# A feed-forward's waits by chunk, its down-projection weights loaded and centred earlier, and its last normalisation on two engines

## The edit

1. A down chunk waits for the four blocks of `hmid` that it reads, and not for the last block of the phase.
2. The first four weight chunks of each down-projection are loaded one at a time in the blocks 36 to 39 of gate and up, and not together at block 43. In the second phase the first two are centred ahead of block 43 and not behind it.
3. In the first down-projection the six loads for the next gate and up (three blocks) are issued in pairs at the chunks 28, 32 and 36, and not all at chunk 34.
4. In the second down-projection the last eight centrings (chunks 36 to 43) alternate on VectorE with the eight statistics operations of the third output quarter, each centring first; before, they stood behind all eight.
5. The last token tile is normalised in four quarters: two on VectorE and two on ScalarE, whose bias (minus mean times reciprocal deviation) one more small VectorE operation computes; before, all four were on VectorE.

```diff
@@ -804,7 +804,7 @@
                 hsl, pb[bu][:, :], sut[:, hb:hb + 1], silt[s][:, :], ALU.mult, ALU.mult),
                 tu, bfree[bg], t_sgu, t_wo_done if p == 0 else t_dn[(0, 4 * NCK - 1)])
         t_gu[(p, hb)] = t1
-        t_h[p] = bfree[bu]
+        t_h[(p, hb)] = bfree[bu]
         if hb + 3 < NHB:
             load_gu(p, hb + 3, t1)
         if (p, hb + 2) in t_gul and (p, hb + 2) not in t_guw:
@@ -857,7 +857,7 @@
         for k in range(4 * NCK):
             e4, ck = k // NCK, k % NCK
             for ti in range(8):
-                t1 = down_mm(0, k, ti, ck == 0, ck == NCK - 1, t_h[0],
+                t1 = down_mm(0, k, ti, ck == 0, ck == NCK - 1, t_h[(0, 4 * ck + 3)],
                              bfree.get(ti) if ck == 0 else None)
                 if ck == NCK - 1:
                     s = nv[0] % 8
@@ -928,10 +928,17 @@
             t3 = rstd_of(sl, t_st[ti])
             n = 4 if ti == 7 else 1
             w = D // n
+            if n > 1:
+                t5 = op("dve", lambda e: e.scalar_tensor_tensor(
+                    sl["sq"], sl["mean"], -1.0, sl["rstd"], ALU.mult, ALU.mult), t3)
             for q in range(n):
                 part = v[:, q * w:(q + 1) * w]
-                t4 = op("dve", lambda e, part=part: e.tensor_scalar(
-                    part, part, sl["mean"], sl["rstd"], ALU.subtract, ALU.mult), t3)
+                if q % 2 == 0:
+                    t4 = op("dve", lambda e, part=part: e.tensor_scalar(
+                        part, part, sl["mean"], sl["rstd"], ALU.subtract, ALU.mult), t3)
+                else:
+                    t4 = op("act", lambda e, part=part: e.activation(
+                        part, part, AF.Identity, scale=sl["rstd"], bias=sl["sq"]), t5)
                 dma(("sp", "act")[q % 2], s_out[(ti + q) % 2],
                     out_dram[(8 + ti) * 128:(9 + ti) * 128, q * w:(q + 1) * w], part, t4)
 
@@ -939,7 +946,7 @@
         for k in range(3 * NCK + 1):
             e4, ck = k // NCK, k % NCK
             for ti in range(8):
-                t1 = down_mm(1, k, ti, ck == 0, ck == NCK - 1, t_h[1],
+                t1 = down_mm(1, k, ti, ck == 0, ck == NCK - 1, t_h[(1, 4 * ck + 3)],
                              bfree.get(ti) if ck == 0 else None)
                 if ck == NCK - 1:
                     evac(e4, ti, t1)
@@ -947,10 +954,10 @@
             if ck == 1 and e4 > 0:
                 for ti in range(8):
                     stats(e4 - 1, ti)
+        late = list(range(3 * NCK + 3, 4 * NCK))
         for ti in range(8):
+            center_wd(1, late.pop(0))
             stats(2, ti)
-        for k in range(3 * NCK + 3, 4 * NCK):
-            center_wd(1, k)
         for ti in range(8):
             for k in range(3 * NCK + 1, 4 * NCK):
                 t1 = down_mm(1, k, ti, False, k == 4 * NCK - 1)
@@ -963,18 +970,17 @@
             for b in range(4):
                 transpose_quarter(NT - 1, b)
             t_sd[0] = dma("sp", s_sd, sd_bc[:, :], sd_in[:, :], t_n2free[NT - 1], t_n2free[NT - 2])
+        if NHB - 8 <= hb < NHB - 4:
+            load_wd(0, hb - NHB + 8, t_r2[NT - 1], t_r2[NT - 2])
         if hb == NHB - 1:
-            for k in range(4):
-                load_wd(0, k, t_r2[NT - 1], t_r2[NT - 2])
             center_wd(0, 0)
             center_wd(0, 1)
 
     gate_up(0, hook_a)
 
     def hook_d(k):
-        if k == 4 * NCK - 10:
-            for hb in range(3):
-                load_gu(1, hb, t_gu[(0, NHB - 1)])
+        if k in (4 * NCK - 16, 4 * NCK - 12, 4 * NCK - 8):
+            load_gu(1, (k - 4 * NCK + 16) // 4, t_gu[(0, NHB - 1)])
         if k == 4 * NCK - 3:
             center_gu(1, 0)
             center_gu(1, 1)
@@ -989,15 +995,15 @@
             ln3_tile(ti)
             if ti + 2 < 8:
                 ln3_load(ti + 2)
+        if NHB - 8 <= hb < NHB - 4:
+            load_wd(1, hb - NHB + 8, t_dn[(0, 4 * NCK - 1)])
         if hb == NHB - 1:
-            for k in range(4):
-                load_wd(1, k, t_dn[(0, 4 * NCK - 1)])
+            center_wd(1, 0)
+            center_wd(1, 1)
 
     gate_up(1, hook_b)
     for k in range(4, 10):
         load_wd(1, k, t_gu[(1, NHB - 1)])
-    center_wd(1, 0)
-    center_wd(1, 1)
     down_b()
 
     Q.wait("sp", *[s.tok for s in s_out])
```

## The program it belongs to

```python
def _qlinear(x, wq, scale):
    W = (wq.astype(jnp.float32) - 128.0) * scale[:, None]
    return jnp.einsum('bsd,hd->bsh', x, W)

# x: 8 x 2048 x 2048, hidden size 5632
x = _layernorm(x + attention(x, ...))
h = jax.nn.silu(_qlinear(x, wq_gate, s_gate)) * _qlinear(x, wq_up, s_up)
x = _layernorm(x + _qlinear(h, wq_down, s_down))
```

## The kernel as it stood

| what | us |
|---|---|
| median of three executions | 3033.59 |
| fastest of them | 3030.71 |
| the profiled execution's own time | 3030.48 |
| span of its slowest core (core 1), the one that the profile shows | 3028.9 |
| span of its other cores (0, 2 to 7) | 3017.3, 3024.9, 3022.4, 3019.5, 3025.9, 3020.2, 3027.9 |
| TensorE busy (matmul) on core 1 | 2943.5 (97%) |
| VectorE busy | 1112.9 (37%) |
| ScalarE busy | 603.1 (20%) |
| GpSimd busy | 213.3 (7%) |
| mean granted TensorE clock on core 1 (full speed is 1) | 0.994 |

### Profiler output for the unedited kernel

How to read it: one execution, slowest core, us unless ns; L and a number is a source line. 1 busy time by engine, 2 the same in 40 slices (tenths; PEclk the granted TensorE clock), 3 DMA queues, 4 the chain that set the end, 5 groups by cost and what they waited for, 6 DMA issues and landing times.

```text
span 3028.9 us, 43253 instructions; the slowest of 8 cores (3017.3 to 3028.9 us)
## 1 busy us (share of the span) xinstructions
PE 2943.5 (97%) x16928; PEld 1517.8 (50%) x16928; DVE 1112.9 (37%) x2185; ACT 603.1 (20%) x1364; POOL 213.3 (7%) x349
## 2 busy tenths in 40 slices
PE   4899999999999999999999999999999999999998
PEld 2566666666665444444444444444444444444443
DVE  5645555555556564112121211111222333212224
ACT  4434444444444111000000000000111111100000
POOL 0000000000000000000000000010000000012220
PEclk9999999999999999999999999999999999999999
DMA  7132413223214563434343435565655555448442
GB/s 200 69 57 46 74 33 68 52 41 64 54 25 150 170 205 112 84 70 84 70 83 70 82 65 104 104 109 143 132 115 122 113 123 126 97 103 189 77 77 112
DMA packets 93944, 293.54 MB, mean 97 GB/s; under 512 B 9008, under 2 KB 33840, under 8 KB 82480
## 3 DMA queue, kind: packets, MB, share of 16 engines
q0 software_dynamic: 46224, 172.05, 33.5%
q1 hardware_dynamic: 46656, 118.02, 11.1%
q10 hardware_dynamic: 864, 0.70, 0.1%
HBM read 412.45 MB, written 50.33 MB: 153 GB/s over the span
## 4 chain that ended last, share of the span: by engine, by line
PE 95%; DVE 1%; DMA 1%; ACT 1%; issue 1%; POOL 0%; DVEq 0%; ACTq 0%; SPq 0%; POOLq 0%
PE pb L789 40%; PE pb L836 19%; PE pb L341 14%; PE pb L372 7%; PE pb L725 7%; PE pb L453 2%; PE pb L472 2%; PE pb L419 1%; ACT xnfmt L313 1%; DMA wdt<-wd 1%; DVE smt L272 1%; PE pb L394 0%; PE pb L707 0%; PE pb L302 0%; DMA xt<-x 0%
## 5 line engine op out<-in xcount | busy, mean ns | idle before, releaser
L789 PE MATMUL pb<-xn2t,wgt 128*128 128x512 bf16 x2816 | 636.5, 379 | 0.0
L789 PE MATMUL pb<-xn2t,wut 128*128 128x512 bf16 x2816 | 636.5, 379 | 0.0
L341 PE MATMUL pb<-xnfmt,wqkt 128*128 128x512 bf16 x2048 | 537.2, 382 | 10.5 <-ACT kgt L364 5.8
L803 DVE SCALAR_TENSOR_TENSOR hmidt<-pb,sutt,silt 128x512 bf16<-128x512 f32 x176 | 132.2, 751 | 908.0 <-PE pb L789 898.3
L836 PE MATMUL pb<-wdt,hmidt 128*128 128x512 bf16 x2048 | 446.8, 380 | 7.3 <-DVE wdt L686 6.1
L789 PEld LDWEIGHTS pb<-xn2t,wut 128*128 128x128 bf16 x2816 | 275.5, 98 | 332.3
L789 PEld LDWEIGHTS pb<-xn2t,wgt 128*128 128x128 bf16 x2816 | 275.6, 98 | 331.9
L799 ACT ACTIVATE silt<-pb,sgtt 128x512 f32<-128x512 f32 x176 | 119.9, 687 | 1288.8 <-PE pb L789 1288.7
L836 PEld LDWEIGHTS pb<-wdt,hmidt 128*128 128x128 bf16 x2048 | 200.8, 98 | 251.5 <-issue 12.0
L372 PE MATMUL pb<-wvt,xnfmt 128*128 128x256 bf16 x2048 | 269.0, 273 | 0.0
L341 PEld LDWEIGHTS pb<-xnfmt,wqkt 128*128 128x128 bf16 x2048 | 173.8, 98 | 142.0 <-issue 20.7
(11 more groups left out here) (73 smaller groups left out, 1867.0 us busy)
## 6 DMA issues: line engine op xcount, KB each, us to landing
wgt<-wg POOLq DMA_DIRECT2D x88, 512.0 KB, 5.2
wut<-wu POOLq DMA_DIRECT2D x88, 512.0 KB, 7.2
wdt<-wd POOLq DMA_DIRECT2D x64, 512.0 KB, 5.9
xt<-x SPq DMA_DIRECT2D x16, 1024.0 KB, 8.9
v1t<-x SPq DMA_DIRECT2D x16, 1024.0 KB, 5.4
r2sp<-v1t SPq DMA_DIRECT2D x16, 1024.0 KB, 3.9
wdx<-wd POOLq DMA_DIRECT2D x24, 512.0 KB, 5.7
wqkt<-wk POOLq DMA_DIRECT2D x16, 512.0 KB, 8.2
```

The source lines that it names most:

```text
L341: t1 = op("pe", lambda e, dc=dc: e.matmul(pb[bank][:, :], w[:, dc * 128:(dc + 1) * 128], xnfm[:, dc * T + b * 512:dc * T + (b + 1) * 512], ...
L789: ins = e.matmul(pb[bank][:, :], w[gu][:, dc * 128:(dc + 1) * 128], xn2[p][:, dc * 1024 + tc * 512:dc * 1024 + tc * 512 + 512], start=(dc ...
L803: bfree[bu] = sil_free[s] = op("dve", lambda e, bu=bu, s=s, hsl=hsl: e.scalar_tensor_tensor(hsl, pb[bu][:, :], sut[:, hb:hb + 1], silt[s][ ...
```

## On the chip

About level: a run takes 0.4% less time than it did.

The changed kernel takes 3019.05 us (plain median of 8 executions; 3018.84 us is the median of the five that the ratio counts), and the ratio to the kernel before is 0.996, with a 95% interval of 0.9942 to 0.9978: 0.4% faster, which is 12 us of 3033.6 us (7 to 18 us by the interval). That is less than the 14.5 us between 3033.6 and 3019.05 us: of the executions of the kernel before that the ratio counts, which took 3028.35, 3030.71 and 3033.59 us, the forecast started from the longest. Executions in which the cores of one die ran at a lower clock are left out of the ratio; they are why the plain median of eight executions of the kernel before is 3122.72 us.

What follows compares the result with a forecast made beforehand. TensorE was taken to bound the kernel, so only its waits and the clock lost behind them could be won: 0.9 + 1.8 + 4.3 + 2.6 + 2.6 + 1.6 = 13.8 us, from 3033.6 to about 3020 us, range 3009 to 3030.

Steps and rivals of the forecast that it cites:

- the last one of the sum: Whole kernel: core 1's 13.8 us turn 3033.6 into about 3020 us; other cores, up to 11.6 us shorter, gain less.
- The start of the first down-projection: First down-projection's start waits 1.2 us for hmid's last product; waits by chunk win about 0.9 us.
- The 4.3 us wait on a late weight load: First down-projection: load issued behind six others; pairs remove the 4.3 us wait and return 2.6 us of clock.
- The start of the second down-projection: Second down-projection starts 1.8 us late behind a centring; centred a block earlier, this goes.
- The 2.6 us behind the statistics: Second down-projection: centring stands behind eight statistics; alternating makes it ready in time, winning 2.6 us plus 1.6 us of clock.
- The last tile on two engines: Kernel's end: VectorE's part halves, but an added operation and ScalarE's DMA issues stand against it; nothing counted.
- The way in which the time might have ended on the other side: First down-projection: chunk 32's load pair meets third-quarter stores; a new wait of some 8 us, ending at 3040 us.
- The term for the clock: Granted clock falls behind the 4.3 and 2.6 us waits; removing them returns 2.6 + 1.6 us.

## Afterwards

### Why the prediction was right in its terms, and the step of it that failed

The prediction forecast 3020 us, 13.6 us less than before, as a sum of four waits and the clock lost behind two of them, all read on core 1. The kernel took 3019.05 us, 0.996 of before, a gain of 12 us (7 to 18 us by the interval). The main cause of the gain is that TensorE's pauses in the feed-forward went: on core 1 9.9 us of waits became 0.5 us, and the some 4 us of lower clock behind two of them went too, so that its four stages together became 13.7 us shorter. The largest part, somewhat under half, is the first down-projection, which fell on core 1 from 310.8 to 304.3 us and is now the same on all eight cores. With the pairs of loads alone, in the kernel before, it took 303.9 us on every core, and the kernel ran 4.9 us (1.5 to 7.9) faster.

The step that failed is the last one of the sum: core 1's gain was taken off the kernel's time whole, and the time at which the cores leave the attention, which moves from one execution to the next, was put at nothing, without a reason. The time is that of the slowest of eight cores, and who that is changes. Before, core 1 was the slowest because it had the longest pause (4.3 us; core 0 had 1.2 us) and was with core 5 the last to begin the feed-forward (1180.3 and 1180.4 us). In thirteen further executions of the kernel before, the slowest was core 1, 2, 3, 5 or 7. After, the feed-forward takes nearly the same time everywhere, and the order of the cores is nearly that in which they leave the attention: core 6 entered the feed-forward latest, at 1181.8 us, and ended last, at 3016.9 us. From there to its end it took 13.5 us less than core 1 before, but it had begun 1.5 us later, and so the slowest span fell by 12.0 us. Over the cores the gain of the span was 9.4 us in the mean, and 6.8 us on core 0. The timed gain alone, 7 to 18 us, cannot tell 12 from 13.6 us; it is the spans of the two profiled executions that show the step.

That the time came within 1 us of the forecast is in part luck. The forecast started from 3033.6 us, where the executions of the kernel before that the ratio counts have a median of 3030.7 us; the sum taken off that would have given 3017 us, against a measured 3018.84 us. A start 2.9 us too high and a gain 1.9 us too large went against each other.

The terms on core 1:

- The start of the first down-projection. It was said to gain 0.9 us, because the second token tile needs a PSUM bank that the same last product frees. Measured: the stage before it lost 1.4 us, and a new gap appeared at the second tile, whose first matmul starts 1.24 us behind the first tile's, where four matmuls take 0.86 us. So the first down-projection takes 304.3 us, 0.4 us more than with the pairs alone, and 1.0 us is won. Mechanism and size were right.
- The 4.3 us wait on a late weight load, with 2.6 us of clock behind it, 6.9 us in all. Measured: 6.9 us (310.8 to 303.9 us with the pairs alone). The cause given was right as well: with the six loads put together at chunk 24, far from any stores, a weight load took 24.31 us and TensorE waited up to 5.1 us on the four cores read.
- The start of the second down-projection, 1.8 us behind a centring. The stage before it lost 1.9 us. No run undid this part alone.
- The 2.6 us behind the statistics, with 1.6 us of clock. Measured 3.9 us in place of 4.2. That the centring "is ready in time" was not quite so: centring and statistics in turn take 1.20 us a pair where TensorE uses a chunk in 0.86 us, so the last centring still comes 0.2 to 1.1 us late over the cores. With the statistics put back first the wait was 2.6 us on all cores.
- The last tile on two engines was counted as nothing, and it is nothing or slightly less: from the reciprocal to the last quarter it now takes 2.65 us in place of 2.19 us, since ScalarE needs 0.81 us for a quarter and stands still for 0.50 us between its two, in which it issues a DMA.
- The way in which the time might have ended on the other side, a load pair at chunk 32 that meets the stores of the third quarter, did not come: VectorE's longest wait for a down weight load fell from 21.0 to 23.1 us to 10.8 to 11.1 us on cores 0 to 3, and TensorE did not wait.

These measured terms are 1.0 + 6.9 + 1.9 + 3.9 - 0.1 = 13.6 us, against the 13.8 us of the sum. The term for the clock was less certain than it was put. The same 2.6 us wait cost 1.7 us of clock on three of eight cores before, on six of eight with the pairs alone, and on one of the four cores read with the statistics first.

### What to carry to other kernels

Loads for a later stage that are issued in one bunch on the queue that also feeds the present stage delay its next load by the whole bunch: count them against the time from the refill of a buffer to its use (here four buffers gave three chunks of 6.9 us, of which a load could take 19.2 us before TensorE waited), and issue them one or two at a time. A pause of TensorE costs more than its length: in the run with pauses made by VectorE alone 4.2 us cost 6.1 us on each of the four cores read, and 2.6 us cost 2.6 or 4.3 us, so the pauses of a few microseconds are worth taking out first. Before work goes to a second engine at the end of a kernel, add up the second engine's own time for its share with what it must issue between, since the slower of the two sets the end (here 2.65 us in place of 2.19 us). And before a gain read on one core is taken for the kernel's, ask which core will be the slowest afterwards.

### What the runs showed of the hardware

The granted clock behind a pause of TensorE can be half of full speed for a few microseconds. Behind the 4.3 us wait of the kernel before, on core 1:

```profile
2065.20:2068.00 2.80, 2.80 (x7) 0.93 (x8) 0.69 (x1) 0.00 (x0) 0.00 (x0) 0.50 1.05 211
```

That is the lower of TensorE's two levels, 1.2 GHz in place of 2.4 GHz, and within 2065 to 2075 us the mean is 0.74; from 2075 us on it is 1.00 again. The Trainium skill, TensorE: Matmul & The Clock Gate, Part 1 (What's actually happening), says the same: "the default state is throttled, and activity releases the throttle." The trace agrees, with 0.50 right behind the pause and 1.00 later.

The length of the pause alone does not decide whether the clock falls. In the changed kernel with the six loads back at chunk 34 a pause of 2.3 us was followed by a loss of 1.8 us on core 0, and one of 3.6 us by next to none on core 7 (their first down-projections were 308.4 and 308.0 us, against 304.3 us without either). The waits of 1.2 and 1.8 us before the two down-projections never cost clock.

Cores with the same program and the same six loads waited between 0.9 and 5.1 us, as the load behind the six took 20.2 to 24.3 us. What makes one core's loads slower than another's, no run here shows.

ScalarE's pass over a quarter (128x512 f32, with scale and bias by partition) took 0.81 us, while VectorE did two in 1.00 us. The Trainium skill, ScalarE: Activation LUTs, Rules for kernel authors, advises VectorE and not ScalarE for additions and multiplications; the trace agrees for this scaling with a bias.
